# A macaron layer (feed-forward, attention, feed-forward): a new order of the engines' lists, and the sums of row halves made by VectorE instead of GpSimd

**Profile.** How to read it: one execution, slowest core, us unless ns; L and a number is a source line. 1 busy time by engine, 2 the same in 40 slices (tenths; PEclk the granted TensorE clock), 3 DMA queues, 4 the chain that set the end, 5 groups by cost and what they waited for, 6 DMA issues and landing times.

```text
span 1105.3 us, 16543 instructions
## 1 busy us (share of the span) xinstructions
PE 1041.6 (94%) x5204; PEld 486.9 (44%) x5204; DVE 835.2 (76%) x1954; ACT 748.3 (68%) x1634; POOL 218.5 (20%) x272
## 2 busy tenths in 40 slices
PE   3986998999999899989999999899899999999998
PEld 1432453544444445544454444354444444444443
DVE  7977969788776677879878786576777776785865
ACT  6742868687777555667768676566577777675875
POOL 0145221222221322201210131121102121030210
PEclk9996999999999899999999999999899999999999
DMA  9642876868664566557656755955667668486665
GB/s 342 136 75 53 177 139 137 150 120 157 129 111 89 112 134 127 100 91 129 108 104 94 139 109 97 171 119 93 130 127 132 124 117 159 92 158 108 129 129 114
DMA packets 436999, 139.78 MB, mean 126 GB/s; under 512 B 425904, under 2 KB 425904, under 8 KB 436400
## 3 DMA queue, kind: packets, MB, share of 16 engines
q1 hardware_dynamic: 430848, 123.00, 59.6%
q0 software_dynamic: 4512, 15.73, 5.1%
q10 hardware_dynamic: 1552, 0.01, 0.1%
HBM read 25.17 MB, written 8.39 MB: 30 GB/s over the span
## 4 chain that ended last, share of the span: by engine, by line
PE 68%; DVE 15%; issue 7%; ACT 4%; DMA 3%; POOL 3%; SPq 0%; DVEq 0%; ACTq 0%; POOLq 0%
PE A L558 28%; PE H L512 18%; PE S L596 7%; PE HG L512 7%; PE S L575 4%; DVE scratch L1056 2%; PE SQ L671 2%; DMA scratch<-scratch 2%; DVE scratch L1037 1%; DMA X<-x 1%; DVE scratch L1050 1%; ACT scratch L797 1%; ACT xT L890 1%; DVE X L1106 1%; DMA Gacc<-WT 1%
## 5 line engine op out<-in xcount | busy, mean ns | idle before, releaser
L558 PE MATMUL A<-wp,scratch 128*128 128x512 fp8e4 x1984 | 473.5, 382 | 8.9 <-DVE X L1106 7.6
L512 PE MATMUL H<-wf,xT 128*128 128x512 fp8e4 x1200 | 303.0, 384 | 25.3 <-POOL wf L415 11.7
L558 PEld LDWEIGHTS A<-wp,scratch 128*128 128x128 f16 x1984 | 194.7, 98 | 249.2 <-issue 15.9
L1056 DVE SCALAR_TENSOR_TENSOR scratch<-scratch,kap 128x512 f16<-128x512 f32 x256 | 196.7, 773 | 44.1 <-ACT scratch L805 43.8
L797 ACT ACTIVATE scratch<-H,hscale 128x512 f32<-128x512 f32 x136 | 92.7, 682 | 154.0 <-PE H L512 142.2
L805 ACT ACTIVATE scratch<-scratch,kap 128x512 f16<-128x512 f32 x256 | 184.8, 722 | 8.4
L512 PEld LDWEIGHTS H<-wf,xT 128*128 128x128 f16 x1200 | 115.8, 99 | 165.8 <-DVE scratch L1050 13.8
L812 ACT ACTIVATE scratch<-scratch 128x512 fp8e4<-128x512 f32 x256 | 158.3, 618 | 1.9
L1044 DVE TENSOR_TENSOR HG<-H,E 128x512 f32<-128x512 f32 x60 | 41.8, 697 | 116.5 <-PE H L512 116.4
L512 PE MATMUL HG<-wf,xT 128*128 128x512 fp8e4 x480 | 125.0, 383 | 0.0
L373 POOL TENSOR_TENSOR pw<-ve,half 128x2 f32<-128x2 f32 (+1 forms) x31 | 24.4, 786 | 360.6 <-DVE ve L978 360.6
(11 more groups left out here) (204 smaller groups left out, 1195.6 us busy)
## 6 DMA issues: line engine op xcount, KB each, us to landing
out<-X SPq DMA_DIRECT2D x32, 256.0 KB, 3.0
X<-x POOLq DMA_DIRECT2D x14, 512.0 KB, 4.3
X<-wfT SPq DMA_DIRECT2D x4, 1024.0 KB, 10.2
scratch<-scratch SPq DMA_TRANSPOSE x256, 3.3
scratch<-WT POOLq DMA_DIRECT2D x12, 256.0 KB, 3.1
Gacc<-WT POOLq DMA_DIRECT2D x12, 256.0 KB, 3.5
X<-wpT SPq DMA_DIRECT2D x2, 1024.0 KB, 16.4
scratch<-wpT SPq DMA_DIRECT2D x2, 1024.0 KB, 16.1
```

Source lines behind the costliest of these rows:

```text
L512: last = nc.tensor.matmul(dst[:], xT_block(G // 2, rows, h, c), wf[:, G % 2, block, c, :], start=start and c == 0 and h == 0, stop=False, ...
L558: last = nc.tensor.matmul(A_of(u)[:], GT[:, Q % T_RING, 4 * h + f, :], wp[:, 4 * j + f, :], start=(first and f == 0 and h == 0), stop=(las ...
L1056: V.scalar_tensor_tensor(g[:, D:2 * D], gf[:, Q % G_RING, :], kap[:, 0:1], g[:, 0:D], ALU.mult, ALU.subtract).then_inc(lo_done, 1)
```

**Old kernel.**

- median of 3 executions: 1102.41 us (1102.34 to 1107.79)
- profiled execution: 1107.09 us, its span 1105.3 us
- TensorE (PE) busy: 1041.6 us, 94%
- VectorE (DVE) busy: 835.2 us, 76%
- ScalarE (ACT) busy: 748.3 us, 68%
- GpSimd (POOL) busy: 218.5 us, 20%
- mean granted TensorE clock: 0.983 of full speed

**Reference program.**

```python
def bitlinear(x, w):                     # both feed-forward matrices
    xn = layer_norm(x)
    x_hat = xn + stop_gradient(absmax_quant(xn) - xn)
    w_hat = w + stop_gradient(ternarize_weights(w) - w)   # sign(round(w/gamma))*gamma
    return einsum('bsd,od->bso', x_hat, w_hat)

def ffn(x, w_fc, w_proj):                # w_fc 2048x512, w_proj 512x2048
    return bitlinear(gelu(bitlinear(x, w_fc)), w_proj)

def attn(x, W, b):                       # W 512x1536
    q, k, v = split(x @ W + b, 3)
    qn = q / norm(q, axis=1);  kn = k / norm(k, axis=1)
    return qn * sum(kn * v, axis=1)

x = x + 0.5 * ffn(layernorm(x), w_fc, w_proj)     # x: 2 x 2048 x 512, float32
x = x + attn(layernorm(x), W, b)
x = x + 0.5 * ffn(layernorm(x), w_fc, w_proj)
```

**Change tried.** The four sums of row halves go from GpSimd's list to VectorE's. The blocks of weights are made earlier in GpSimd's list: right after the ternary quarters they come from. Three squares of a group are taken together, one step later. The attention rows use the buffer `ub` instead of `vb`, the rows for the Gram reduction another buffer (`q_rows`, in `qT`), and steps of the Gram reduction, the turning of `U`, the q rows and the transposes of the row pieces move by a few steps.

```diff
@@ constants
-        QW = [[ub[:, 0, :], ub[:, 1, :]], [Gacc[:, 0, :], Gacc[:, 1, :]]]
+        q_rows = qT[:].rearrange("p k t -> p (k t)")[:, 0:2048].bitcast(F32)
+        QW = [[q_rows[:, 0:D], q_rows[:, D:2 * D]], [Gacc[:, 0, :], Gacc[:, 1, :]]]
-        G_AT = (11, 13, 14, 15)
-        Q_STEP = [10, 12, 14, 16, 18, 20, 22, 24]
+        G_AT = (12, 13, 14, 15)
+        U_AT = ((2, 15), (3, 3), (3, 7), (3, 11))
+        Q_STEP = [11, 13, 15, 17, 19, 21, 23, 25]
@@ SyncE
-                    if 0 < n < 2 * NT - 1 and s == 12:
-                        for i in range(3):
+                    if 0 < n < 2 * NT - 1 and s in (10, 12):
+                        for i in (0,) if s == 10 else (1, 2):
                             turn_x(2 * n, i)
@@ GpSimd
-            def sum_rows(K):
-                ...
             def tile(n, gram, nxt):
...
-                sum_rows(2 * n - 1)
...
                 if r == STEPS:
+                    load_row(o, 0, DC + 3, 8)
+                    load_row(o, 1, 2 * DC + 3, 9)
                     load_row(o, 0, 0, 10)
...
-                if nxt:
-                    sum_rows(2 * n)
...
             load_x(4)
+            pool.wait_ge(tern_f, 5)
+            make_blocks(0)
             ln_pow_F(1)
+            make_T1(0)
+            pool.wait_ge(tern_f, 7)
+            make_blocks(1)
             pool.wait_ge(tern_p, 4)
             nc.gpsimd.memset(hlA[:, 0, :, D:D + 2], 1.0).then_inc(one_set, 1)
             nc.gpsimd.memset(hlA[:, 1, :, D:D + 2], 0.0).then_inc(one_set, 1)
-            make_blocks(0)
-            sum_rows(0)
             ln_pow_F(2)
-            make_blocks(1)
-            make_T1(0)
@@ TensorE
-                        pe.wait_ge(blocks_made, 7 + G)
+                        pe.wait_ge(blocks_made, 4 * (G + 1))
@@ ScalarE, tile
                         if G > 0:
                             p, at = (n, s) if s > 0 else (n - 1, STEPS)
-                            square(p, at - 2)
-                            square(p, at - 1)
+                            for q in (3, 2, 1):
+                                square(p, at - q)
...
-                        square(n, s - 2)
@@ VectorE
+            def sum_rows(K):
+
+                tt = V.tensor_tensor
+                dve.wait_ge(ln_v["F"], SUB + 2 * K + 2)
+                dve.wait_ge(ln_lo["F"], SUB + 3 * K)
+                tt(row_half(S1), row_half(S3), row_half(A22), ALU.add).then_inc(x_summed, 1)
+                dve.wait_ge(x_summed, 4 * K + 1)
+                tt(row_half(S3), row_half(A11), row_half(S3), ALU.subtract).then_inc(x_summed, 1)
+                tt(row_half(S2), row_half(S1), row_half(A11), ALU.subtract).then_inc(x_summed, 1)
+                dve.wait_ge(x_summed, 4 * K + 3)
+                tt(row_half(S4), row_half(A12), row_half(S2), ALU.subtract).then_inc(x_summed, 1)
@@ VectorE, next_rows
-                if s == 8:
+                if s == 7:
                     ln_var("F", K + 1)
-                if s == 9:
+                if s == 8:
                     scale_F(K + 1)
-                if s == 10:
                     row_F(K)
-                if s == 11:
-                    stats_F(n, 1, with_q)
-                if s == 12:
-                    low_F(K, 0)
-                if s == 13:
-                    low_F(K, 1)
-                    low_F(K, 2)
+                    sum_rows(K)
+                if s in (10, 12, 13):
+                    low_F(K, (10, 12, 13).index(s))
+                if s == 12:
+                    stats_F(n, 1, with_q)
@@ VectorE, tile
                     if s == 0:
                         scale_F(2 * n)
                         row_F(2 * n - 1)
+                        sum_rows(2 * n - 1)
...
-                    if s in (3, 4):
+                    if s in (2, 3, 4):
                         low_F(2 * n - 1, s - 2)
```

More of the change, by code:

```diff
@@ L336, in _ @@
                 for s in range(STEPS):
[L337 to L341, removed]
-                    if 0 < n < 2 * NT - 1 and s == 12:
-                        for i in range(3):
+                    if n > 0 and s in (2, 3, 4):
+                        turn_x(2 * n - 1, s - 2)
+                    if n == 0 and s in (11, 13, 14):
+                        turn_x(0, (11, 13, 14).index(s))
+                    if 0 < n < 2 * NT - 1 and s in (10, 12):
+                        for i in (0,) if s == 10 else (1, 2):
                             turn_x(2 * n, i)
@@ L349, in _ @@
                     turn_g(STEPS * n + s)
-                    if n in (2, 3) and s in (4, 6, 8, 10):
-                        turn_U(4 * (n - 2) + (s - 4) // 2)
+                    if (n, s - 2) in U_AT or (n, s) == (3, 1):
+                        k = 2 * (U_AT.index((n, s - 2)) if s > 1 else 0)
+                        turn_U(k)
+                        turn_U(k + 1)
                     if NT - 1 <= n < 2 * NT - 2 and s in (6, 7, 8, 9):
@@ L406, in make_blocks @@
                 tt(w[:, T3], w[:, B22], w[:, B12], ALU.subtract, saturate=False).then_inc(blocks_made, 1)
-                pool.wait_ge(blocks_made, 3 * q + 1)
+                pool.wait_ge(blocks_made, 4 * q + 1)
                 tt(w[:, T2], w[:, T3], w[:, B11], ALU.add, saturate=False).then_inc(blocks_made, 1)
-                pool.wait_ge(blocks_made, 3 * q + 2)
+                pool.wait_ge(blocks_made, 4 * q + 2)
                 tt(w[:, T4], w[:, B21], w[:, T2], ALU.subtract, saturate=False).then_inc(blocks_made, 1)
@@ L438, in tile @@
                     load_row(o, 0, 2, 13)
-                    load_row(o, 1, 3, 14)
                 if n < NT - 1:
@@ L443, in tile @@
                     rsqrt(pwA[:], veA[:], ln_pre["A"], ln_pow["A"], n - 1)
+                if r == STEPS:
+                    load_row(o, 1, 3, 14)
                 if n == 1:
@@ L466, in tile @@
                 if r == 0:
-                    for g in range(2, DC):
-                        load_row(o, 0, DC + g, 3 * g - 1)
-                        load_row(o, 1, 2 * DC + g, 3 * g)
+                    load_row(o, 0, DC + 2, 5)
+                    load_row(o, 1, 2 * DC + 2, 6)
             def load_row(o, slot, block, terms):
@@ L641, in quad @@
                     last.then_inc(gt_ready, 1)
-                if r == 7:
+                if r == 8:
                     pe.wait_ge(gt_saved, 2 * (o + 1))
@@ L653, in quad @@
                     last.then_inc(mean_ready, 1)
-                if r == 8:
+                if r == 9:
                     pe.wait_ge(mean_saved, o + 1)
@@ L752, in row_Q @@
                 wait(act, ln_lo["Q"], SUB * k)
+                act.wait_ge(ln_lo["A"], SUB * min(NT - 3 + max(k, 1), NT))
                 at = SUB * k + s
@@ L764, in high_A @@
                 act.wait_ge(ln_v["A"], SUB * k + s + 1)
-                nc.scalar.activation(hlA[:, 0, s, 0:D], vb[:, s % 2, :], ACT.Copy).then_inc(ln_hi["A"], 1)
+                nc.scalar.activation(hlA[:, 0, s, 0:D], ub[:, s % 2, :], ACT.Copy).then_inc(ln_hi["A"], 1)
             def high_F(K, i):
@@ L830, in quad @@
                     last.then_inc(gt_saved, 1)
-                if r == 9:
+                if r == 10:
                     act.wait_ge(mrow_ready, o + 1)
@@ L837, in rows @@
                     high_F(2 * n - 1, (0, 1, 3).index(s))
-                if with_gram and s in (7, 8):
-                    for i in (2 * (s - 7), 2 * (s - 7) + 1):
+                if with_gram and s in (7, 9):
+                    for i in (s - 7, s - 6):
                         high_A(n - 1, i)
[L841 to L845, removed]
+                if nxt and s in (9, 11, 12):
+                    high_F(2 * n, (9, 11, 12).index(s))
+                if with_q and s in (1, 2, 3, 5):
+                    row_Q(n - (NT - 2), (1, 2, 3, 5).index(s))
             def tile0(hooks):
@@ L919, in scaled @@
             def scaled(n, b):
[L921 to L924, removed]
+                if (n, b) in U_AT:
+                    act.wait_ge(u_scale, 1)
+                    k = 2 * U_AT.index((n, b))
                     for i in (k, k + 1):
@@ L943, in _ @@
                         row_Q(0, i)
-            square(2 * NT - 1, STEPS - 2)
-            square(2 * NT - 1, STEPS - 1)
+            for q in (3, 2, 1):
+                square(2 * NT - 1, STEPS - q)
         @block.vector
@@ L1007, in ln_low @@
             def ln_low(kind, k, s, dst):
-                buf = ub if kind == "Q" else vb
                 dve.wait_ge(ln_hi[kind], SUB * k + s + 1)
-                V.tensor_tensor(dst[:, 1, s, 0:D], buf[:, s % 2, :], dst[:, 0, s, 0:D], ALU.subtract
+                V.tensor_tensor(dst[:, 1, s, 0:D], ub[:, s % 2, :], dst[:, 0, s, 0:D], ALU.subtract
                                 ).then_inc(ln_lo[kind], 1)
@@ L1015, in row_A @@
                 if s < 2:
-                    dve.wait_ge(ln_lo["F"], SUB + 3 * (2 * k + 2))
+                    dve.wait_ge(ln_lo["F"], SUB)
+                    wait(dve, ln_lo["A"], SUB * k)
```

(115 more changed lines are left out.)

21 lines of the change are left out of this document (1 added, 20 removed).

**After the run.** Slower: a run takes 2.0% more time than it did.

| | before | after |
|---|---|---|
| median | 1104.24 us (4 runs, 1102.34 to 1107.79) | 1125.18 us (4 runs, 1120.97 to 1134.49) |
| ratio | | 1.0195, 95% interval 1.0146 to 1.0244 |
| profiled execution, span | 1107.09 us, 1105.3 us | 1125.41 us, 1123.6 us |
| TensorE, VectorE, GpSimd busy | 1041.6, 835.2, 218.5 us | 1048.0, 866.8, 118.8 us |

A forecast was written before the change was run, and what follows sets the result against it. TensorE, busy for 94% of the span, was taken to bound the kernel. Tile 0's end 8, clock 2.5, late sums and scales 8, less 1.5 of new waits, gave 17 us: 1102.4 to 1085 us, range 1069 to 1097.

The forecast's parts named there:

- The end of tile 0: Start of tile 1: earlier weight blocks save 8 of the 11.7 us TensorE wait, plus 2 to 3 us from the clock.
- the late sums and the attention scales: TensorE's 9.9 us of waits for VectorE's second block-group sum, and 772 to 780 us: 8 us gained, clock included.
- the crowded step 8: VectorE's list in late tiles, 53.49 to about 57 of 70 us: still fits, but new waits cost 1 to 2 us.
- The cost of the sums on VectorE: VectorE takes over 120 sums, 256 wide, from GpSimd: some 340 ns each, 41 us in all.
- The way to the other side: VectorE's list, some 5% longer, delays block sums over 1.5 us in each of 15 tiles: about 1110 us; slower 0.07.

**Why the prediction was wrong.**

1085 us was forecast, within 1069 to 1097; the kernel went from 1104.2 to 1125.2 us. The main cause is the new order of VectorE's list in tiles 1 to 8. There TensorE waits once in every group of four steps for `seed_c12`, a sum that VectorE makes of two blocks, and the one of step 9 now comes late. The stretch takes 22.8 us longer (542.3 us became 565.2): TensorE's idle time in it goes from 19.9 to 36.1 us, and the other 6.6 us are longer busy time, most of it from a granted clock that was at half for 27.3 us there instead of 17.1, a part that differs between executions. In the whole kernel TensorE's waits for `seed_c12` go from 3.5 to 31.4 us. Two moves make the idle time, each taken back alone in VectorE's list:

- `hidden`, which makes the low half of a step's activated block out of what ScalarE delivers, stands ahead of the statistics and rows in the third step of a group. VectorE works its list in order and stood idle for ScalarE while ready work lay behind: in tiles 1 to 8 it was idle in front of these instructions for 11.2 us before, 42.8 after, and 17.8 with the move taken back. So mended the kernel took 1110.3 us, 1.0031 times the kernel before, against 1.0195 for the whole change, and TensorE's idle time in tiles 1 to 8 was 26.8 us, 9.3 less. The time fell by more than that; its executions also had a higher mean granted clock (0.977 to 0.988, against 0.974 to 0.983 for the whole change).
- Scale, rows and sums of the next tile's first pair, 3.8 us, stand in step 8 ahead of the seed, beside attention's rows, which stood there before. With this work one step later the kernel took 1119.2 us, 1.0100 times the kernel before, and the idle time was 29.3 us, 6.8 less.

The two returns of idle time, 9.3 and 6.8 us, add up to 16.1 of the 16.2 us, as far as one profiled execution of each can tell. Taking back both together was not tried. The sums themselves are not the cause there: in the new order with the sums back on GpSimd the idle time was 35.4 us.

Point by point:

- **The end of tile 0, forecast at 8 us gained and 2 to 3 more from the clock.** The wait for the last weight block did go, 11.7 us. But this step failed in its sign: the blocks were said to be made "in time in which GpSimd waited", as if that were free. VectorE's work of that time was on TensorE's path. Beside GpSimd's block sums VectorE's instructions took 1.89 us instead of 0.16, 3.97 instead of 2.35 and 4.45 instead of 1.00 for a pair of rows; over that stretch it lost 11 us (the four sums began at 67.7 us, with the blocks late at 56.6). TensorE got new waits of 5.9 and 3.2 us, the granted clock fell to half within the first of them (65.3 to 79.0 us), and tile 1's first seed came at 100.4 us, 2.6 later than before, not 10 sooner: TensorE's idle time up to there hardly changed (30.4 and 30.1 us), and the matmuls ran longer at the slow clock. With only the blocks made late it came at 94.0 us, with 27.1 us of idle time. What there was to gain came from the sums alone: in the old order with the sums on VectorE it came at 93.9 us. The trace of before showed the hold-up at 82 to 91 us, where a pair of rows took 4.45 us beside block sums, but in a gap in which TensorE waited for the last of these blocks in any case.

The Trainium skill, page "SBUF — State Buffer", section "SBUF: two separate sides", calls the port pair that VectorE and GpSimd share "an exclusive lock, not a bandwidth split", held for the whole instruction. The lock concerns a VectorE instruction in a two-port mode, or one with two SBUF inputs while GpSimd's instruction reads SBUF. The trace agrees: the two-element instruction with two SBUF inputs took 1.89 us beside a block sum of 1.99 us.

- **8 us from the late sums and the attention scales.** Where the scales are made, in tiles 9 and 10, the kernel gained 5.4 us, 3.2 of it idle time of TensorE and the rest its clock; which move brought it was not tested. The waits for `make_c22`, the second sum of a group, fell from 9.9 us to 0.8. What failed is the step that the new order, with short work ahead of the rows, only shortens this path. At `make_c22` it did, but the seed, the sum before it on the same path, had 3.5 us of waits before and stands in no term of the forecast, and there the order does the opposite, 31.4 us.
- **1 to 2 us of new waits for the crowded step 8.** This is the step with the largest error: the right place and the wrong size. Tiles 1 to 8 lost 22.8 us, 16.2 of it idle time of TensorE; 6.8 of that went with the pair's work and 9.3 with the wait for ScalarE, which the forecast did not have. It was sized by VectorE's mean load, 53.49 us busy of 70 in a late tile. Late tiles have no Gram work, and there the change costs nothing (287.2 us in tiles 11 to 15 against 288.9), but tiles 1 to 8 do, and ahead of the seed of step 9 the list had no room.
- **The cost of the sums on VectorE.** 340 ns each was forecast, 41 us in all. They took 418 to 425 ns, 50.8 us in all, and 1.6 us for four with their waits on each other. That they fit was roughly right: in the old order with the sums on VectorE the kernel was 1.0060 times the one before, most of it from tiles 11 to 15; in the new order with the sums on GpSimd it was 1.0155, not resolved from the 1.0195 with them on VectorE.
- **The way to the other side** named late block sums in each of 15 tiles, from a list some 5% longer, and 1110 us, at a chance of 7 in 100. The late sum is what came, but by the order and not by the longer list, and in tiles 1 to 8 alone: the seed of step 9 came 2.6 to 6.4 us late in seven of these eight, where over 1.5 us in each of 15 had been named. It deserved far more, since nothing that had been read from the trace excluded it.

Open: the 6.9 to 8.5 us that tiles 11 to 15 lose when VectorE makes the sums in step 10. TensorE's waits there come in pieces of about 1 us: with the whole change and the pair's work at its old steps on the seed and on transfers, in the old order on the rows that VectorE updates after the projection. What each owes to what was not taken apart. Nor was it found why VectorE still stands idle in front of `hidden` for 69.0 us in the whole kernel with the move taken back, against 44.1 before.

**What to carry to other kernels.**

When work moves within the list of an in-order engine, add up what stands between two of the instructions that the bottleneck waits for, wait by wait, in the fullest tile; the engine's mean load says nothing about it. Don't put an instruction that depends on another engine ahead of ready work: its wait becomes everybody's. And before GpSimd's work is moved into a stretch, look who is on the path there: next to it VectorE's instructions, small ones too, can take as long as GpSimd's do.

**What was not expected of the hardware.**

- An instruction of VectorE on 128x2 elements took 1.89 and 1.93 us beside GpSimd's block sums of 1.99 us, and 0.16 us without them; a pair of 128x512 rows took 4.45 us instead of 1.00. Not every instruction is held up: the statistics of two rows, started at 47.19 us in the changed kernel and overlapping a block sum from 47.66 to 49.68, took their usual 1.28 us.
- The 256-wide float32 sums took VectorE 418 to 425 ns each, more than half of the 684 ns of the 512-wide ones, and GpSimd 722 to 1031 ns, by which of the four it was.
